# A rewritten front for a fused SSM and ternary feed-forward kernel

## The chip, the cores and the metric

The kernel runs on the 8 cores of one Trainium2 chip, one batch element per core, the same program on each. The metric is the device time of the slowest core in microseconds. A core's engines run side by side and meet at semaphores: TensorE (PE, matmuls), VectorE (DVE), ScalarE (ACT), GpSimd (POOL) and SyncE (SP, which here only issues DMAs).

## The reference, cut to what matters

```python
xn = _layernorm(x, axis=-1)
x = x + _L0_attn_ref(xn, ...) + _L0_ffn_ref(xn, W1, b1, W2, b2)

def _L0_attn_ref(x, log_A, B_param, C_param, D_param, log_dt, ln_gamma, ln_beta, W_out, b_out):
    residual = x
    mu = jnp.mean(x, axis=-1, keepdims=True)
    var = jnp.mean(jnp.square(x - mu), axis=-1, keepdims=True)
    xn = (x - mu) / jnp.sqrt(var + LN_EPS) * ln_gamma + ln_beta
    dt = jnp.exp(log_dt)
    dA = jnp.exp(-jnp.exp(log_A) * dt[:, None])
    dB = B_param * dt[:, None]
    def step(h, u):
        h = dA * h + dB * u[..., None]
        y = jnp.einsum('dn,bdn->bd', C_param, h) + D_param * u
        return (h, y)
    _, ys = jax.lax.scan(step, h0, jnp.swapaxes(xn, 0, 1))
    y = jnp.swapaxes(ys, 0, 1)
    return residual + jnp.einsum('btd,ed->bte', y, W_out) + b_out

def _L0_ffn_ref(x, W1, b1, W2, b2):   # _ternary: -1, 0 or 1, by half the mean of |W|
    h = jax.nn.gelu(jnp.einsum('bsd,fd->bsf', x, _ternary(W1)) + b1, approximate=False)
    return jnp.einsum('bsf,df->bsd', h, _ternary(W2)) + b2
```

Per core: 2048 time steps, 1024 channels, 64 states per channel, 4096 hidden units.

## The kernel before

The decay rates of all states lie close together, so the scan over time is written as a short series: with powers of the difference to a common rate `LAM0`, a chunk of 128 time steps needs four matrices of coefficients within the chunk (`PP`, k = 0 to 3, and an identity, `NU` = 4, for D) and 21 running sums per channel (`S`) for all earlier chunks. Time is cut into M = 16 chunks.

*The front.* SyncE fetches the rows, A (`lA`), B and C (`lBC`), and x. ScalarE forms `dte` (exp of the broadcast log_dt) and exp of A. VectorE makes `wk[0]` to `wk[5]`, each the one before times `lG`. TensorE sums them over the states (`moment`), VectorE multiplies the result by gamma (`mrg`), and TensorE spreads the rows over all partitions (`bc_pair`, four pairs, after a first one for D); ScalarE evicts them as `gm[k]` (`gm_evict`). `moment_columns` turns the same sums into per-channel columns, from which VectorE makes the factors of the state (`mst` and part of `Va`).

*A chunk c.* VectorE takes the statistics (`stats`, `aggregate`), ScalarE the root (`sqrt1`), VectorE the reciprocal and the second variance (`finish_pair`), ScalarE normalises (`normalise`, tile `xn`) and takes a second root (`sqrt2`). TensorE transposes xn into `xT` (`transpose_x`, evicted by `xT_evict`), for the feed-forward part. VectorE makes five products `u[k]` = xn times gm[k] and scales the two tables by the second layernorm's `rstd2`: `cQs` (21 columns) and `PP` (640 columns) (`make_u`). TensorE: `chunk_Q` (the chunk's running sums), `ssm_local` (40 matmuls: five products by eight blocks of channels), `transpose_V` and `ssm_state` (the part from earlier chunks, from `VTs`, evicted by `VT_evict`), both into pY; ScalarE evicts pY as `yT`, TensorE multiplies by W_out (`wout`, 16 matmuls, pW), ScalarE evicts that (`yW_evict`) and GpSimd stores it. Beside it ScalarE sums the absolute values of one W1 piece per chunk (`abs1`).

Every engine's program is written out in order by hand, and an engine never overtakes: the row order of each engine and the semaphores are all that sets the order. x has four tiles, u, yT, VTs, yws and PP two each; pY, pW, pX and pQ are the four PSUM tiles of two banks.

*Behind the chunks.* The mean of |W1| is formed, W1 is quantised, then come four blocks of feed-forward matmuls in (`mm1`) and four out (`mm2`), where TensorE is busy without a break.

## Time and profile before

| | us |
|---|---|
| median of 3 runs (597.66 to 598.51) | 598.28 |
| the profiled execution | 596.93 |
| its span, slowest core (593.6 to 595.0) | 595.0 |
| TensorE busy, share of the span | 576.2, 97% |
| VectorE busy | 268.7, 45% |
| ScalarE busy | 232.4, 39% |

### The profile page before, as it was taken

How to read it: one execution, taken by the hardware profiler on the slowest of the kernel's cores; microseconds unless marked ns; L12 is line 12 of the kernel's file. 1: busy time of each engine (PE TensorE's matmuls, PEld its weight loads, DVE VectorE, ACT ScalarE, POOL GpSimd, SP SyncE). 2: the span in 40 equal slices, each digit the busy share in tenths (PEclk: the TensorE clock that was granted, in tenths of full speed). 3: DMA queues.
4: the chain of work that ended last, by engine and by line, in shares of the span. 5: the costliest groups of instructions: out<-in, count | busy, mean ns of one | idle time of the engine just before them, and what ended most of it. 6: DMA issues, size and time to landing. Idle time of an engine off the chain costs nothing.

```text
span 595.0 us, 9011 instructions; the slowest of 8 cores (593.6 to 595.0 us)
## 1 busy us (share of the span) xinstructions
PE 576.2 (97%) x3450; PEld 294.5 (49%) x3450; DVE 268.7 (45%) x437; ACT 232.4 (39%) x301; POOL 19.2 (3%) x34
## 2 busy tenths in 40 slices
PE   5779999999999999999999999999999999999998
PEld 1467776776444444444444444444444444444445
DVE  6777888864999200000099861132222322222232
ACT  3659999996443777775334344000000000000000
POOL 6000000001000000000000000000000000000000
PEclk9779999999999999999999999999999999999999
DMA  8998989778688455660109971033333333333331
GB/s 199 198 283 284 296 258 316 265 238 286 230 324 268 145 208 213 211 213 0 66 25 307 307 213 80 3 134 114 112 129 137 116 106 107 107 106 107 106 109 69
DMA packets 21769, 104.02 MB, mean 175 GB/s; under 512 B 2998, under 2 KB 3382, under 8 KB 14816
## 3 DMA queue, kind: packets, MB, share of 16 engines
q1 hardware_dynamic: 18148, 92.10, 48.2%
q0 software_dynamic: 3280, 11.27, 6.4%
q8 instruction: 28, 0.46, 0.4%
q10 hardware_dynamic: 300, 0.09, 0.1%
q14 instruction: 13, 0.11, 0.1%
HBM read 89.04 MB, written 16.78 MB: 178 GB/s over the span
## 4 chain that ended last, share of the span: by engine, by line
PE 93%; DVE 2%; issue 2%; ACT 1%; DMA 1%; DVEq 1%; SPq 0%; ACTq 0%
PE pQ L1012 10%; PE pQ L993 9%; PE pY L1012 9%; PE pY L993 9%; PE pW L1012 9%; PE pX L993 9%; PE pW L993 9%; PE pX L1012 9%; PE pW L908 8%; PE pY L884 6%; PE pQ L926 1%; PE pY L891 1%; DMA lBC_s<-abc 1%; PE pX L853 1%; PE pQ L872 1%
## 5 line engine op out<-in xcount | busy, mean ns | idle before, releaser
L1012 PE MATMUL pQ<-w2q,h 128*128 128x512 fp8e4 (+1 forms) x288 | 59.6, 367 | 0.0
L993 PE MATMUL pQ<-xT,w1q 128*128 128x512 bf16 x256 | 57.9, 379 | 0.6 <-DVE w1q L783 0.6
L993 PE MATMUL pY<-xT,w1q 128*128 128x512 bf16 x256 | 57.9, 379 | 0.0
L993 PE MATMUL pW<-xT,w1q 128*128 128x512 bf16 x256 | 57.9, 379 | 0.0
L993 PE MATMUL pX<-xT,w1q 128*128 128x512 bf16 x256 | 57.9, 379 | 0.0
L1012 PE MATMUL pY<-w2q,h 128*128 128x512 fp8e4 x256 | 55.9, 379 | 0.0
L1012 PE MATMUL pW<-w2q,h 128*128 128x512 fp8e4 x256 | 55.9, 379 | 0.0
L908 PE MATMUL pW<-woT,yT 128*128 128x512 bf16 x240 | 54.2, 379 | 0.3 <-ACT yws L548 0.3
L1012 PE MATMUL pX<-w2q,h 128*128 128x512 fp8e4 (+1 forms) x256 | 52.5, 366 | 0.0
L708 DVE TENSOR_TENSOR u<-xn,gm 128x1024 bf16<-128x1024 bf16 x80 | 49.5, 683 | 0.2 <-ACT xn L499 0.2
L1012 PEld LDWEIGHTS pQ<-w2q,h 128*128 128x128 bf16 x288 | 28.1, 97 | 30.7
L884 PE MATMUL pY<-PP,u 128*128 128x128 bf16 x640 | 42.3, 230 | 0.0
L993 PEld LDWEIGHTS pQ<-xT,w1q 128*128 128x128 fp8e4 x256 | 25.0, 98 | 31.0 <-issue 1.1
L1012 PEld LDWEIGHTS pY<-w2q,h 128*128 128x128 bf16 x256 | 25.1, 98 | 30.2
L1012 PEld LDWEIGHTS pW<-w2q,h 128*128 128x128 bf16 x256 | 25.1, 98 | 30.2
L993 PEld LDWEIGHTS pX<-xT,w1q 128*128 128x128 fp8e4 x256 | 25.1, 98 | 30.2
L993 PEld LDWEIGHTS pY<-xT,w1q 128*128 128x128 fp8e4 x256 | 25.0, 98 | 30.2
L993 PEld LDWEIGHTS pW<-xT,w1q 128*128 128x128 fp8e4 x256 | 25.0, 98 | 30.2
L884 PEld LDWEIGHTS pY<-PP,u 128*128 128x128 bf16 x640 | 39.8, 104 | 0.3
L1012 PEld LDWEIGHTS pX<-w2q,h 128*128 128x128 bf16 x256 | 25.1, 98 | 27.0
L908 PEld LDWEIGHTS pW<-woT,yT 128*128 128x128 bf16 x240 | 22.7, 98 | 25.4 <-issue 0.5
L802 DVE TENSOR_REDUCE tot<-ab 128x1 f32<-128x16 f32 x1 | 0.2, 170 | 76.5 <-ACT junk L602 76.5
(132 smaller groups left out, 587.5 us busy)
## 6 DMA issues: line engine op xcount, KB each, us to landing
kr<-w SPq DMA_DIRECT2D x20, 1024.0 KB, 5.8
p<-w SPq DMA_DIRECT2D x13, 1024.0 KB, 7.1
g<-w SPq DMA_DIRECT2D x9, 1024.0 KB, 9.5
gx<-x SPq DMA_DIRECT2D x16, 512.0 KB, 6.7
scr_yw<-yws POOLq DMA_DIRECT2D x16, 512.0 KB, 8.3
xr<-x SPq DMA_DIRECT2D x16, 512.0 KB, 5.9
yr<-scr_yw SPq DMA_DIRECT2D x16, 512.0 KB, 6.7
out<-osb SPq DMA_DIRECT2D x15, 512.0 KB, 3.1
```

Source lines behind the costliest of these rows:

```text
L708: dv.tensor_tensor(u[c % 2][k][:, :], xn[c % 4][:, :], gm[k][:, :], ALU.mult)
L802: dv.tensor_reduce(tot[:, 1:2], ab2[:, :], AX.X, ALU.add).then_inc(s_tot2, 1)
L853: inst = te.transpose(xbank[c % 2][:, b * 128:(b + 1) * 128], xn[c % 4][:, b * 128:(b + 1) * 128], cID[:, :])
L872: inst = te.transpose(vbank[:, i * 128:(i + 1) * 128], Va[c % 2][:, i * 128:(i + 1) * 128], cID[:, :])
L884: te.matmul(pY[:, bs], u[c % 2][k][:, bs], PP[c % 2][:, k * 128:(k + 1) * 128], start=(k == 0 and b == 4 * hb), stop=False)
L891: inst = te.matmul(pY[:, b * 128:(b + 1) * 128], VTs[c % 2][:, (b // 2) * 128:(b // 2 + 1) * 128], wv[b % 2][:, c * 128:(c + 1) * 128], st ...
L908: inst = te.matmul(pO[i][:, hf * 512:(hf + 1) * 512], yT[i % 2][:, b * 128:(b + 1) * 128], woT[:, q:q + 512], start=(b == 0), stop=(b == 7))
L926: inst = te.matmul(pQ[0:NMR, 512:1024], cC[:, k * NMR:(k + 1) * NMR], wk[k][:, :], start=(k == 0), stop=(k == NKX - 1))
L993: inst = te.matmul(pA[n % 8], w1q8[:, f * 1024 + k * 128:f * 1024 + (k + 1) * 128], x3[:, k, :, :], start=(k == 0), stop=(k == 7))
L1012: inst = te.matmul(out_psum(e, n, cs), h[b][:, f * BT + tk * 128:f * BT + (tk + 1) * 128], w2q8[:, f * 1024 + cs.start:f * 1024 + cs.stop] ...
```

## The change

The front is written in another order, and the loop over chunks starts at chunk 2.

- SyncE fetches B and C before A, starts x when these have landed, and issues the tables `PF` and `cQ` itself, between x[0] and x[1] (before, GpSimd did, behind its memsets). `wk[0]` no longer waits for A.
- `moment` is in two groups: the first four (all that the merge needs) into one bank of pQ, the last two into the other, later. Two rows `mrow` and sixteen small matmul passes of `moment_columns` in place of one row and eight passes.
- Statistics are taken in groups [0], [1], [2, 3], [4, 5], ... instead of pairs from 0. Chunk 0 is normalised on VectorE.
- The five broadcasts go to pW, pY, pW, pX, pY. The first SSM goes to pW, the others to pY (`pS`), so `ssm_local(1)` can run before `yT_evict(0)`; `ssm_state(0)` and `ssm_state(1)` come after it.
- Products are signalled one by one, the identity's first; `ssm_local` waits for each, and the tables are scaled before them. For chunks 1, 2 and 3 ScalarE scales `PP` (`scale_PP`).
- 12 and 8 filler matmuls (`keep_clock`) before the moments and before the merge.

```diff
-K_ORDER = [0, 1, NU] + list(range(2, NU))
+K_ORDER = [NU] + list(range(NU))
+GROUPS = [[0], [1]] + [[c, c + 1] for c in range(2, M, 2)]
+    pS = [pW if i == 0 else pY for i in range(M)]
+    pB = [pW, pY, pW, pX, pY]
# SyncE
+                sy.dma_start(lBC[:, :], abc_in.ap()[:, 512:1536]).then_inc(d_abc, 16)
                 sy.dma_start(lA[:, :], abc_in.ap()[:, 0:512]).then_inc(d_lA, 16)
-                sy.dma_start(lBC[:, :], abc_in.ap()[:, 512:1536]).then_inc(d_abc, 16)
-                sy.wait_ge(d_lA, 16)
+                sy.wait_ge(d_abc, 16)
...
+                    if c == 0:
+                        sy.dma_start(PF[:, :], cP_in.ap()).then_inc(d_PF, 16)
+                        sy.dma_start(cQ[:, :], cQ_in.ap()).then_inc(d_tab, 16)
# ScalarE
+                def scale_PP(c):
+                    if c == 1:
+                        ac.wait_ge(d_PF, 16)
+                    ac.wait_ge(s_rs2, GROUP_OF[c] + 1)
+                    if c >= 2:
+                        ac.wait_ge(s_ssm, c - 1)
+                    ac.activation(PP[c % 2][:, :], PF[:, :], AF.Copy, bias=0.0,
+                                  scale=rstd2[:, c:c + 1]).then_inc(s_PP, 1)
# VectorE
+                finish1(0)
+                dv.drain()
+                dv.tensor_scalar(xn[0][:, :], gx[0][:, :], rstd[:, 0:1], sb[:, 0:1],
+                                 ALU.mult, ALU.add).then_inc(s_xn, 1)
...
                 def make_u(c):
                     dv.wait_ge(s_xn, c + 1)
                     if c >= 2:
                         dv.wait_ge(s_ssm, c - 1)
+                    scale_tables(c)
                     for k in K_ORDER:
+                        product(c, k).then_inc(s_u, 1)
...
+                stats_group(1)
+                power(5)
+                finish1(1)
+                stats(2)
                 make_u(1)
+                state_factors()
+                make_V(1)
...
# TensorE
+                    for n, k in enumerate(K_ORDER):
+                        te.wait_ge(s_u, NK * c + n + 1)
+                        for b in range(8):
...
+                te.wait_ge(s_zero, 1)
+                keep_clock(12)
                 te.wait_ge(d_cC, 16)
-                for k in range(NKX):
+                for k in range(NU):
                     moment(k)
...
+                transpose_x(1)
+                moment_columns()
+                chunk_Q(0)
+                ssm_local(1)
+                te.wait_ge(d_we, 32)
                 transpose_V(0)
-                transpose_x(1)
-                chunk_Q(0)
...
+                ssm_state(0)
+                chunk_Q(1)
+                transpose_V(1)
+                ssm_state(1)
+                wout(0)
+                transpose_x(2)
+                transpose_V(2)
+                transpose_x(3)
+                for c in range(2, M):
```

ScalarE before, from the second eviction of yT (chunk 1, first row) to the third (chunk 2, last row); xT is a transposed chunk, sd the root, yws the result of `wout`, rwC a piece of W1:

```order
L541 ACTIVATE yT_86<-pY 128x1024
L509 ACTIVATE xT<-pX 128x1024
L516 ACTIVATE VTs_93<-pQ 128x512
L499 ACTIVATE xn_81<-gx_101,sb,rstd 128x1024
L492 ACTIVATE sd_150<-y_149,cst 128x2
L534 ACTIVATE rwC,ab_155<-rwC 128x2048
L548 ACTIVATE yws_105<-pW 128x1024
L541 ACTIVATE yT_85<-pY 128x1024
```

ScalarE in the changed kernel, from behind the second eviction of yT to the third:

```order
L519 ACTIVATE PP_110<-PF,rstd_152 128x640
L509 ACTIVATE xn_84<-gx_104,sb,rstd 128x1024
L519 ACTIVATE PP_111<-PF,rstd_152 128x640
L528 ACTIVATE xT<-pX 128x1024
L535 ACTIVATE VTs_93<-pQ 128x512
L567 ACTIVATE yws_105<-pW 128x1024
L528 ACTIVATE xT<-pX 128x1024
L553 ACTIVATE rwC,ab_156<-rwC 128x2048
L495 ACTIVATE sd<-mv,cst 128x2
L509 ACTIVATE xn_81<-gx_101,sb,rstd 128x1024
L501 ACTIVATE sd_151<-y_150,cst 128x2
L560 ACTIVATE yT_85<-pY 128x1024
```

Between the two evictions stand six pieces before and eleven now: two scalings of PP, a second normalisation, a second xT and the first root (sd from mv) of a group are added.

TensorE before, from the moment columns (L935) to the first `ssm_local` (L884); L853 transposes xn, L872 transposes V, L862 is `chunk_Q`:

```order
L935 MATMUL pQ<-cCs,mrow 128x12 x4
L843 MATMUL pY<-mrg,sel_126 128x512 x2
L843 MATMUL pW<-mrg,sel_126 128x512 x2
L853 MATMUL pX<-cIDb,xn_81 128x128 x8
L872 MATMUL pQ<-cIDb,Va_95 128x128 x4
L853 MATMUL pX<-cIDb,xn_82 128x128 x8
L862 MATMUL pQ<-cQsb_99,xn_81 128x21 x8
L884 MATMUL pY<-PP_110,u_0_71 128x128 x4
```

TensorE in the changed kernel, from the last moment columns to the first transposition of V; L948 is `ssm_local(1)`, L931 the transposition:

```order
L1001 MATMUL pQ<-cCs,mrowB 128x12
L921 MATMUL pQ<-cQsb_99,xn_81 128x21 x8
L948 MATMUL pY<-PP_111,u_4_80 128x128 x8
L948 MATMUL pY<-PP_111,u_0_76 128x128 x8
L948 MATMUL pY<-PP_111,u_1_77 128x128 x8
L948 MATMUL pY<-PP_111,u_2_78 128x128 x8
L948 MATMUL pY<-PP_111,u_3_79 128x128 x8
L931 MATMUL pQ<-cIDb,Va_95 128x128 x4
```

The first transposition of V stood ahead of all of the SSM; now it stands behind the local parts of chunks 0 and 1, and the moment columns stand behind the local part of chunk 0.

## Rows read from the trace of the kernel before

**Rows 1.** The page, 40 slices of the span, 14.9 us each.

```profile
PE   5779999999999999999999999999999999999998
PEclk9779999999999999999999999999999999999999
```

**Rows 2.** Spans and mean granted clocks of two cores.

```profile
core 2: 593.6 us, clock 0.985
core 6: 595.0 us, clock 0.985
```

**Rows 3.** Timeline: start, duration, engine, line; core 2 first, then core 6.

```profile
48.18 1.02 ACT L541 ACTIVATE yT<-pY 128x1024 bf16<-128x1024 f32 x1 [0.52 <-PE pY L891]
...
49.51 1.02 ACT L541 ACTIVATE yT<-pY 128x1024 bf16<-128x1024 f32 x1 [0.52 <-PE pY L891]
54.84 0.30 ACT L486 ACTIVATE sd<-mv,cst 128x2 f32<-128x2 f32 x1
57.01 0.38 PE L872 MATMUL pQ<-cIDb,Va 128*128 128x128 bf16 x4 [0.20 <-DVE Va L726]
63.94 1.02 ACT L541 ACTIVATE yT<-pY 128x1024 bf16<-128x1024 f32 x1 [0.88 <-PE pY L891]
```

**Rows 4.** DMA issues (last column: us to landing), then the timeline to the merge.

```profile
lBC_s<-abc SPq DMA_DIRECT2D x1, 512.0 KB, 6.1
lA_s<-abc SPq DMA_DIRECT2D x1, 256.0 KB, 3.4
4.90 1.97 SPq L328 DMA_DIRECT2D gx<-x  x4
8.10 0.69 DVE L673 TENSOR_TENSOR lBC_s<-lBC_s,dte 128x512 f32<-128x512 f32 x1 [1.28 <-DMA lBC_s<-abc]
9.71 7.61 PE L926 MATMUL pQ<-wk,cCs 128*12 128x512 f32 x12 [3.77 <-DVE wk L675]
12.15 0.69 DVE L628 BATCH_NORM_STATS2 bns<-gx 128x6 f32<-128x512 f32 x1
17.50 0.68 DVE L692 TENSOR_TENSOR mrg<-pQ,gh 8x512 bf16<-8x512 f32 x1 [1.15 <-PE pQ L926]
```

**Rows 5.** Timeline, pieces of a chunk, by start; the 18.38 row is core 5's.

```profile
5.45 0.58 ACT L473 ACTIVATE dte<-pY 128x512 f32<-128x512 f32 x1
18.38 1.68 PE L935 MATMUL pQ<-cCs,mrow 12*128 12x12 f32 x8
19.18 0.95 PE L935 MATMUL pQ<-cCs,mrow 12*128 12x12 f32 x8
26.00 0.55 DVE L714 TENSOR_SCALAR PP<-PF,rstd 128x640 bf16<-128x640 f32 x1
26.46 3.09 DVE L708 TENSOR_TENSOR u<-xn,gm 128x1024 bf16<-128x1024 bf16 x5
27.03 4.43 PE L884 MATMUL pY<-PP,u 128*128 128x128 bf16 x40
31.25 0.66 PE L891 MATMUL pY<-wv,VTs 128*128 128x128 bf16 x8
34.19 1.24 ACT L499 ACTIVATE xn<-gx,sb,rstd 128x1024 bf16<-128x1024 f32 x1 [0.90 <-DVE y L653]
42.45 1.02 ACT L541 ACTIVATE yT<-pY 128x1024 bf16<-128x1024 f32 x1 [2.55 <-PE pY L891]
46.52 2.39 PE L884 MATMUL pY<-PP,u 128*128 128x128 bf16 x40
```

**Rows 6.** Stretches of core 6: PE busy (instructions), granted clock, DMA; then a wait.

```profile
22.00:31.00 9.00, 7.03 (x67) 0.50 1.01 203
31.50:34.50 3.00, 0.41 (x8) 1.00 1.01 340
35.00:41.00 6.00, 4.98 (x52) 0.50 0.78 227
45.00:60.00 15.00, 14.80 (x172) 1.00 0.96 271
...
35.68 1.01 PE L853 MATMUL pX<-cIDb,xn 128*128 128x128 bf16 x8 [3.78 <-ACT xn L499]
```

More of the change, by code:

```diff
@@ L551, in _ @@
                 gm_evict(0)
-                ac.wait_ge(s_mrg, 1)
-                ac.activation(mrow[0:NMR, :], pQ[0:NMR, 512:1024], AF.Copy, bias=0.0,
-                              scale=1.0).then_inc(s_mev, 1)
+                sqrt1(0)
                 gm_evict(1)
-                sqrt1(0)
                 gm_evict(2)
-                normalise(0)
+                sqrt2(0)
                 gm_evict(3)
                 gm_evict(4)
-                sqrt2(0)
-                normalise(1)
-                xT_evict(0)
+                ac.activation(mrow[0][0:NMR, :], pQ[0:NMR, 512:1024], AF.Copy, bias=0.0,
+                              scale=1.0).then_inc(s_mev, 1)
+                xT_evict(0)
+                sqrt1(1)
+                sqrt2(1)
+                normalise(1)
+                scale_PP(1)
+                ac.wait_ge(s_mrow, 2)
+                ac.activation(mrow[1][0:NMR, :], pQ[0:NMR, 0:512], AF.Copy, bias=0.0,
+                              scale=1.0).then_inc(s_mev, 1)
+                xT_evict(1)
                 VT_evict(0)
-                xT_evict(1)
-                sqrt1(1)
+                yT_evict(0)
+                VT_evict(1)
+                sqrt1(2)
                 normalise(2)
-                sqrt2(1)
-                for c in range(M):
+                sqrt2(2)
+                yT_evict(1)
+                scale_PP(2)
+                normalise(3)
+                scale_PP(3)
+                xT_evict(2)
+                VT_evict(2)
+                yW_evict(0)
+                xT_evict(3)
+                abs1(0)
+                sqrt1(3)
+                normalise(4)
+                sqrt2(3)
+                for c in range(2, M):
                     yT_evict(c)
@@ L683, in _ @@
                 stats(0)
-                dv.drain()
-                power(4)
-                stats(1)
-                dv.drain()
-                power(5)
-                aggregate(0)
                 dv.wait_ge(s_mrow, 1)
@@ L748, in _ @@
+                dv.drain().then_inc(s_u, 1)
+                for k in range(NU):
+                    dv.wait_ge(s_gm, BC_ORDER.index(k) + 1)
+                    product(0, k).then_inc(s_u, 1)
+                stats_group(1)
+                power(5)
+                finish1(1)
+                stats(2)
                 make_u(1)
-                stats(2)
+                state_factors()
+                make_V(1)
                 stats(3)
                 dv.drain()
-                aggregate(1)
@@ L753, in _ @@
-                finish_pair(1)
-                finish_pair2(1)
-                for c in range(M):
-                    if c % 2 == 1 and c // 2 + 2 < 8:
-                        finish_pair(c // 2 + 2)
-                    if c + 1 < M:
+                aggregate(2)
+                finish1(2)
+                make_V(2)
+                make_u(2)
+                stats_group(3)
+                for c in range(1, M):
+                    if c % 2 == 1 and c + 3 < M:
+                        finish1(GROUP_OF[c + 3])
+                    if 3 <= c + 1 < M:
@@ L857, in chunk_Q @@
                 def chunk_Q(c):
-                    te.wait_ge(s_u, c + 1)
+                    te.wait_ge(s_u, NK * c + 1)
                     if c >= 1:
@@ L937, in moment_columns, with keep_clock @@
                     inst.then_inc(s_mom, 1)
+                def keep_clock(n):
+                    for _ in range(n):
+                        te.matmul(pX[:, 512:640], Va[0][:, 0:128], Va[0][:, 0:128],
+                                  start=True, stop=True)
+                te.wait_ge(s_zero, 1)
+                keep_clock(12)
                 te.wait_ge(d_cC, 16)
-                for k in range(NKX):
+                for k in range(NU):
                     moment(k)
-                te.wait_ge(s_exp, 2)
+                te.wait_ge(s_exp, 1)
@@ L953, in _ @@
+                moment(4)
+                ssm_local(0)
+                te.wait_ge(s_gm, 4)
                 te.wait_ge(d_cid, 16)
                 transpose_x(0)
-                transpose_V(0)
-                transpose_x(1)
-                chunk_Q(0)
-                te.wait_ge(s_gm, NU + 1)
-                te.wait_ge(d_we, 32)
-                for c in range(M):
-                    if c >= 1 and c + 1 < M:
+                moment(5)
+                transpose_x(1)
+                moment_columns()
@@ L964, in _ @@
                     ssm_state(c)
+                    if c == 2:
+                        wout(1)
                     if c + 2 < M:
```

209 lines of the change are left out of this document (114 added, 95 removed).

## The prediction

> **What bounds the kernel now.** I read the page first. In its 40 slices TensorE is under nine tenths only in the first three, and only the second and third have a low granted clock [rows 1]. So whatever this change gives or takes must come from the first 45 us. The chain of waits says the same: from `wout(0)` at 43 us on it is matmuls, one behind the other, with short breaks where the weights of the first layer are quantised.
>
> Then I looked for a mark behind which both kernels run the same code. Before ScalarE evicts chunk 2's SSM output (`yT_evict(2)`), both have done the same matmuls except `wout(1)`, and from it on the loops of ScalarE, VectorE and TensorE are the same instructions in nearly the same order. I call its start Y2. It is 49.51 us on core 6 and 48.18 on core 2, and their spans are 595.0 and 593.6 [rows 2, 3]: span minus Y2 is 545.5 and 545.4. A core that reaches Y2 1.3 us earlier ends 1.4 us earlier, so nothing further back absorbs it.
>
> Why it is ScalarE that carries this on: behind Y2 it needs 54.84 - 49.51 = 5.33 us (two evictions, V's eviction, a normalisation, an `abs`) until it takes the root for the next two chunks. VectorE waits for that root with the state update, and TensorE with the transposition of V, which starts at 57.01 and even here waits 0.20 us [rows 3]. So that transposition is at Y2 + 7.5, whatever TensorE had done by then, and the next such eviction at 63.94 = Y2 + 14.4.
>
> **The change, step by step.** *To the merge (`mrg`).* B and C are fetched ahead of A. A's 256 KB landed 3.4 us behind the issue, and B and C, issued second, 6.1 us behind it [rows 4]; issued first at 1.47 they should land at about 5.4, so `lB` is scaled at 5.9 instead of 8.10. The powers come 1.3 us earlier (they now wait for A, 1 us behind B and C), and `stats(0)` at 10.9 instead of 12.15 if x has landed (it was issued at 4.90 before, now 0.5 us later). The merge waits for four moments instead of six: twelve passes took 7.61 us [rows 4]. The first now waits for its constants (issued 2.35, estimated 8), the fourth for `wk3`, and all is done at 12 if the clock is full and near 13.5 at half. The merge then starts at 12.2 instead of 17.50. That is 5.3 us won; 13.7 is the other end.
>
> *From the merge to st(0)*, the end of `ssm_state(0)`, which before comes 14.4 us behind the merge, at 31.9 [rows 4, 5]. Now much that ran side by side is in one line. Variance, `power(4)`, the root and its finish take 2.3 us. The normalisation of chunk 0 on VectorE has no row of its own: the nearest are 0.55 us for 640 columns and 1.24 for 1024 on ScalarE [rows 5], and I take 0.85, so it is done at 15.4. One product and the two tables with their drains give `s_u` at 17.1. Four products at 0.6 each (five took 3.09) are done at 19.6, TensorE with them at 20.1. The transposition of x, its eviction, root and finish of chunk 1 (0.5 + 0.9 + 1.4) put `normalise(1)` at 22.9, done at 24.1. The finish of the table and `scale_PP(1)` (0.9 us; its cost between 0.58 for 512 columns and 1.02 for 1024, which is 0.6 from start to start) let ScalarE evict the second moment row until 25.8. Only then come `moment_columns`, `chunk_Q(0)` and the whole of `ssm_local(1)`, and behind these the first transposition of V. The moment columns are now sixteen passes instead of eight, and eight took 0.95 us at full clock and 1.68 at half, on core 5 [rows 5]: 1.9 or 3.3. `ssm_local` takes 2.25 us from start to start at full clock and 4.2 at half [rows 5]. With 0.3 for `chunk_Q` and 1.5 to 2.1 for transposition, eviction and `ssm_state`, st(0) is at 31.8 at full clock, and at 35.7 at half.
>
> I take the half. The granted clock was 0.50 from 22 to 31 us, where TensorE was busy for 7.03 of 9 us [rows 6]; now it has two transpositions and one moment between 20 and 25.8, so it has less to do there than when it fell. The Trainium skill, TensorE: Matmul & The Clock Gate, section on the HAM clock gate, says that activity releases the clock and idleness takes it back; by that rule the 20 filler matmuls are there to hold 2.4 GHz. They stand at 6 and at 12 us, ahead of the stretch in question, so the rule speaks for the moments alone; were it to hold for all, the sum would be that of the first rival.
>
> *From st(0) to Y2.* ScalarE: `yT_evict(0)`, `VT_evict(1)`, root, finish, `normalise(2)`, second root: 3.9 us, and `yT_evict(1)` starts at 39.6 (35.7 at full clock) instead of 42.45. From there to Y2 it was 7.06 us, 0.52 of it waiting [rows 3, 5]. Now it must do, start to start: yT 0.92, two `scale_PP` 1.2, two normalisations 2.26, two xT 1.82, VT 0.48, yW 0.93, `abs1(0)` 1.89, root with its finish 1.2, second root 0.18: 10.9 us. The row order above shows it: five pieces more than before stand between the two evictions. So what TensorE wins is not passed on; this is the step that decides. At half clock `wout(0)` (3.45 us at full) ends late enough for `xT_evict(2)` to wait, 0 to 1.7 us; I take 0.4. Y2 is 39.6 + 10.9 + 0.4 = 50.9, which is 1.4 us later than 49.51. The ends are 35.7 + 10.9 = 46.6 and 53.5 (merge at 13.7 and the full wait).
>
> *Behind Y2.* TensorE is early: `ssm_local(3)` waits for `yT_evict(2)` (Y2 + 1.0), takes 2.25, `ssm_state` and a transposition follow until Y2 + 4.2, and then it stands idle until Y2 + 7.5, some 3.3 us. Before it stood for 3.78 us ahead of the transposition at 35.68, and the clock, 1.00 from 31.5 to 34.5, was 0.50 from 35 to 41 [rows 6]. What that stretch cost: `ssm_local(1)` in it at 4.2 instead of 2.25 us, with the rest up to 2.9. Now it would be `wout(2)`, on the path. Bounds 0 and 2.9; I take 1.5, since the gap is a little shorter and TensorE has dense work ahead of it. The same skill page, section HAM oscillation, describes just such bursts between waits as paying for the ramp each time; the trace agrees in the one gap it has.
>
> *Edits at nothing.* Tables on the SP queue instead of POOL's: both are needed at 16.4, 9 us behind the issue (the loads of x behind them wait, but `stats(1)` now comes only at 19.6). Single signals for the products: `chunk_Q` and `ssm_local` did not wait for them in the steady state, where TensorE is busy for 14.80 of 15 us [rows 6]. `wout(0)` in pX/pW: the first SSM in pW frees pY for chunk 1, which is what allows `ssm_local(1)` ahead of `yT_evict(0)`; counted above. If one of these covers is gone (`woT`, now behind a later x[1]), `wout(0)` waits 1 to 2 us; that is in the upper end.
>
> **Sum**, against the profiled execution: Y2 +1.4, clock behind it +1.5, so the span is 595.0 + 2.9 = 597.9 and the execution, which lies 1.93 us over its span, 599.8. That execution (596.93) is 1.35 under the median of the runs, so the forecast is 598.28 + 2.9 = 601.2 us.
>
> **Rivals.** *The clock holds* (chance 0.27, faster). The fillers and the earlier dense matmuls keep 2.4 GHz through the front. Y2 is then 46.6 to 47.7 (merge up to 1 us late), the gap costs nothing: 1.8 to 2.9 us less, 595.4 to 596.5. For it: the dense work that the new front has before 20 us, and that the same core had 1.00 from 31.5 to 34.5 with next to nothing to do [rows 6]. Against: the same core at 0.50 from 22 to 31 with more to do than now.
> *Even* (0.19). Y2 at 47 to 48 and the clock lost in the gap, or Y2 at 49.5 with none lost: within 1.2 us of 598.3. It needs half of the half-clock costs not to occur.
> *ScalarE is not the bound and TensorE's lead counts.* TensorE ends `ssm_state(2)` at 43 to 46 instead of 49.4; if the lead were kept it would be 3 to 6 us faster, 592 to 595. Against it stands the fixed distance of 7.5 us behind Y2 [rows 3]; 0.04, inside the chance for faster.
> *The change doesn't do what it says*, as when B and C land no earlier since both share the same transfer engines: the merge at 13.7, and 602.7; it is the upper part of the forecast.
>
> **Chances.** Slower, the forecast, 0.50, its own range 599.5 to 604; faster 0.31; within 0.2% 0.19. 0.2% is 1.2 us, about what a measurement of this kernel tells from no change. The range for all: 595.4 to 603.8, which leaves out the last rival but one and the worst sum of ends.
>
> **What would show it.** Right: the merge near 12.2; `ssm_local(1)` at 4 us or more with a granted clock of 0.5; about 11 us between the second and the third eviction of yT; Y2 near 51; an idle stretch of TensorE of about 3 us that ends with VectorE's Va, and span minus Y2 above 545.5. Wrong: Y2 under 48, a clock of 1.0 from 25 to 35 us, or a transposition of V that comes less than 7 us behind Y2.

## The result: 1.5% slower, and the profile after

| | before | after |
|---|---|---|
| median of the runs | 597.97 us (597.12 to 598.51) | 606.94 us (606.69, 606.94, 607.17) |
| ratio, 95% interval | | 1.0151 [1.0131, 1.0171] |
| the profiled execution | 596.93 us | 606.69 us |
| span of the slowest core | 595.0 | 604.9 |
| span of the middle core | 594.4 | 602.0 |

Executions in which cores of one die ran some per cent longer at a lower granted clock (one of 626.97 us among four here) are left out of every median and ratio in this document. "Middle core" is the median of the eight cores' spans. The forecast was 601.2 us in a range of 595.4 to 603.8: the direction was right, the loss three times as large.

The slices of the page answer to [rows 1]. TensorE was under nine tenths in the first three and in the last; now it is also in the fifth. Its granted clock is low in the second and third, as before, and again in the fifth:

```profile
PE   6689799999999999999999999999999999999998
...
PEclk9769799999999999999999999999999999999999
```

Core 6 is the slowest of both kernels. On VectorE, GpSimd, ScalarE and TensorE it goes so up to the merge (start us, duration, engine, line, what, and in brackets the idle time before and what ended it):

```profile
3.58 3.86 DVE L705 CAST selb<-rows 2x256 bf16<-2x256 f32 x1
...
5.46 1.83 POOL L454 MEMSET wv<- 128x2048 bf16 x1
...
7.40 0.63 ACT L482 ACTIVATE lA_s<-lA_s 128x512 f32<-128x512 f32 x1 [1.66 <-DMA lA_s<-abc]
...
9.91 4.57 PE L991 MATMUL pQ<-wk,cCs 128*12 128x512 f32 x8
...
14.66 0.68 DVE L724 TENSOR_TENSOR mrg<-pQ,gh 8x512 bf16<-8x512 f32 x1 [1.22 <-PE pQ L991]
```

The cast of `selb` took 3.86 us and ended 0.15 us behind GpSimd's second memset (the row shown; the first ran from 3.71). `lBC` had landed 4.2 us behind its issue at 1.47, but VectorE could not scale it before 7.36. From there VectorE works without a break (lB, `wk[0]`, A, `lG`) until the powers start at 9.99; before they started at 9.97. ScalarE waits for A until 7.40 (6.37 to 9.29 on the eight cores); before it took the same exp at 4.91. Where A was there by 7.96, on seven cores, the powers start at 9.98 or 9.99 all the same, so it is VectorE's row behind the cast that sets them; only on core 7, where both loads came late, do they start at 11.30. The merge starts at 14.66, and at 14.7 to 16.7 on the eight cores; before at 16.3 to 17.5.

From the merge to the third eviction of yT, which is Y2 of the forecast:

```profile
16.97 0.81 DVE L731 TENSOR_SCALAR xn<-gx,rstd,sb 128x1024 bf16<-128x1024 f32 x1
...
19.83 4.42 PE L948 MATMUL pW<-PP,u 128*128 128x128 bf16 x40 [0.93 <-DVEq L799]
...
25.21 1.02 ACT L528 ACTIVATE xT<-pX 128x1024 bf16<-128x1024 bf16 x1 [4.65 <-PE pX L912]
...
27.51 1.23 ACT L509 ACTIVATE xn<-gx,sb,rstd 128x1024 bf16<-128x1024 f32 x1
...
30.61 0.57 PE L1001 MATMUL pQ<-cCs,mrowA 12*128 12x12 f32 x2 [0.77 <-ACT mrowB L585]
...
33.59 0.58 PE L1001 MATMUL pQ<-cCs,mrowB 12*128 12x12 f32 x2
...
34.33 4.43 PE L948 MATMUL pY<-PP,u 128*128 128x128 bf16 x40
...
39.28 0.60 ACT L535 ACTIVATE VTs<-pQ 128x512 bf16<-128x512 bf16 x1 [7.91 <-PE pQ L931]
...
40.02 0.61 PE L955 MATMUL pW<-wv,VTs 128*128 128x128 bf16 x8 [0.84 <-ACT VTs L535]
...
44.65 1.00 ACT L560 ACTIVATE yT<-pY 128x1024 bf16<-128x1024 f32 x1
...
56.42 1.00 ACT L560 ACTIVATE yT<-pY 128x1024 bf16<-128x1024 f32 x1
```

Both `ssm_local(0)` and `ssm_local(1)` take 4.4 us, against 2.39 at full clock [rows 5] (3.7 to 4.2 on the other cores, where the clock is at half for a part of each), and the second stands behind sixteen passes of moment columns (30.61 to 34.17, eight rows like the two shown). Only then comes V's first transposition: ScalarE had waited 7.91 us for it. The third eviction starts at 56.42; it was 49.51 [rows 3].

Behind Y2 TensorE waits once for `Va`, on every core. On core 6 the clock falls behind this wait; on the other seven it stays at 1.00 until 75 us. Core 6, and then the stretch on core 6 and on core 0:

```profile
64.22 0.59 PE L931 MATMUL pQ<-cIDb,Va 128*128 128x128 bf16 x4 [3.16 <-DVE Va L793]
...
65.03 5.83 PE L972 MATMUL pW<-woT,yT 128*128 128x512 bf16 x15 [0.22 <-issue]
```

```profile
64.00:70.00 6.00, 5.56 (x16) 0.51 0.94 300
```

```profile
64.00:70.00 6.00, 6.00 (x79) 1.00 1.00 341
```

Span minus Y2 is 548.5 on core 6 and 546.1 to 546.8 on the others (545.4 to 546.0 before). On core 6 the 3.0 us all lie between Y2 and the eviction of chunk 5: 24.5 us, where the other cores take 21.7 and all cores took 21.4 before; 2.4 of them are `wout(2)` at half clock, 5.83 us for some 3.4. From the eviction of chunk 5 on core 6 takes 524.0, as before (524.0 to 524.6). The other seven have their 0.6 to 1.3 us mostly behind that eviction (524.5 to 525.1). a1 below, with the same code there, has 524.0 on all eight cores, so this part isn't the change's.

What ScalarE did in these stretches shows how long the line in front of it has become. Busy time of ScalarE on core 6, before and after (stretch, its length, busy, granted clock of TensorE, DMA share, GB/s):

```profile
20.00:30.00 10.00, 7.80 (x11) 0.55 1.04 191
30.00:40.00 10.00, 5.57 (x8) 0.67 0.86 270
40.00:50.00 10.00, 7.03 (x9) 0.92 0.94 264
50.00:60.00 10.00, 9.54 (x13) 1.00 0.99 273
```

```profile
20.00:30.00 10.00, 4.02 (x8) 0.67 1.01 200
30.00:40.00 10.00, 1.97 (x3) 0.54 0.57 161
40.00:50.00 10.00, 7.93 (x11) 0.83 0.48 164
50.00:60.00 10.00, 8.98 (x13) 1.00 0.91 279
```

From 20 to 40 us ScalarE did 13.4 us of work before and 6.0 after, although three scalings of PP and a moment row were added to what it must do by Y2. From 50 to 60 us it is busy for 9.5 and 9.0 of 10 us and has little room to catch up; but nor has TensorE, which is busy for 14.80 of 15 us there [rows 6]. These rows don't tell which of the two keeps the loss.

### The profile page after: what moved, and what is told of

It reads as the page before. It is cut to its first block, busy times and chain, and to the rows that moved or that the text cites. A ratio compares the mean times of both kernels' runs of the same rounds, so it can differ in the third digit from the quotient of the medians.

```text
span 604.9 us, 9158 instructions; the slowest of 8 cores (601.0 to 604.9 us)
## 1 busy us (share of the span) xinstructions
PE 581.8 (96%) x3463; PEld 298.9 (49%) x3478; DVE 271.5 (45%) x441; ACT 234.6 (39%) x306; POOL 18.3 (3%) x32
## 4 chain that ended last, share of the span: by engine, by line
PE 89%; ACT 3%; DVE 2%; DMA 2%; issue 2%; DVEq 1%; ACTq 0%; POOLq 0%
PE pQ L1100 10%; PE pQ L1081 9%; PE pY L1100 9%; PE pX L1081 9%; PE pW L1100 9%; PE pW L1081 9%; PE pY L1081 9%; PE pX L1100 9%; PE pW L972 7%; PE pY L948 4%; DMA scr_yw<-yws 2%; PE pX L912 1%; PE pY L955 1%; PE pQ L991 1%; PE pW L948 1%
## 5 line engine op out<-in xcount | busy, mean ns | idle before, releaser
L948 PE MATMUL pY<-PP,u 128*128 128x128 bf16 x600 | 37.9, 225 | 0.1
L948 PEld LDWEIGHTS pY<-PP,u 128*128 128x128 bf16 x600 | 35.6, 101 | 0.4 <-issue 0.2
```

What stands on the lines that cost most here:

```text
L948: te.matmul(pS[c][:, bs], u[c % 2][k][:, bs], PP[c % 2][:, k * 128:(k + 1) * 128], start=(n == 0 and b % 4 == 0), stop=False)
```

## The experiments

Medians, and the ratio to the kernel before, measured beside each. The middle core is taken over all runs of a kernel; before it is 594.5 to 594.9, and the slowest core about 1 longer.

| kernel | us | ratio, 95% | middle core |
|---|---|---|---|
| the change | 606.94 | 1.0151 [1.0131, 1.0171] | 601.9 |
| a1 memsets behind the cast | 604.33 | 1.0107 [1.0082, 1.0133] | 600.2 |
| a2 no fillers | 605.60 | 1.0134 [1.0114, 1.0154] | 601.0 |
| a3 PP on VectorE | 607.52 | 1.0168 [1.0149, 1.0187] | 602.7 |
| a4 V(0) inside ssm_local(1) | 604.40 | 1.0113 [1.0094, 1.0132] | 601.8 |
| c1 V(0) before ssm_local(1) | 606.23 | 1.0144 [1.0129, 1.0159] | 603.3 |
| c2 columns in the wait | 600.11 | 1.0040 [1.0027, 1.0054] | 597.5 |
| d1 abs1(0) late | 604.78 | 1.0120 [1.0105, 1.0135] | 601.9 |
| e4 fillers in the gap | 606.01 | 1.0137 [1.0121, 1.0153] | 602.1 |
| b1 before, four moments first | 599.53 | 1.0031 [1.0019, 1.0044] | 594.8 |
| e3 the same, rows first | 600.47 | 1.0046 [1.0031, 1.0062] | 596.4 |
| e1 = a1 + c2 + d1 | 600.91 | 1.0047 [1.0029, 1.0065] | 597.3 |
| e2 = e1, statistics(1) early | 603.60 | 1.0091 [1.0075, 1.0107] | 598.0 |
| f1 V early in all chunks | 608.84 | 1.0190 [1.0173, 1.0207] | 606.3 |
| f2 = c2 + f1 | 604.68 | 1.012, two runs, no interval | 602.0 |
| f3 = e1 + f1 | 605.84 | 1.0142 [1.0127, 1.0157] | 602.4 |
| f4 = f3, x(0) first | 604.65 | 1.0121 [1.0105, 1.0138] | 601.5 |
| g1 = c2 + V(4) early | 599.37 | 1.0029 [1.0018, 1.0041] | 596.3 |
| g2 = e1 + x(0) first + V(4) early | 598.96 | 1.0016 [1.0007, 1.0025] | 594.5 |

**The cast and the fillers (a1, a2).**

```diff
 # GpSimd, a1
                 gp.memset(Va[1][:, :], 0.0).then_inc(s_zero, 1)
+                gp.wait_ge(s_rD, 1)
                 gp.memset(wv[0][:, :], 0.0)
 # TensorE, a2
-                keep_clock(12)
-                keep_clock(8)
```

> The changed kernel with one edit: GpSimd's two wv memsets wait until VectorE has cast selb. Theory (memsets of GpSimd hold back VectorE's cast, 3.86 us instead of about 1): the cast takes 1.2 us or less, lBC is scaled at about 6 instead of 7.36, the merge starts 1 to 2 us earlier, Y2 too, 605 to 606 us. Rival (the cast waits for something else, or another wait ends last ahead of the merge): cast still near 3.8 us or merge still near 15 us, time 607.

> The changed kernel without its 20 filler matmuls. Theory (they stand on the path ahead of the first moment and lift the clock too late to help): the first moment starts at 8.9 instead of 9.9, merge 0.5 to 1 us earlier or the same, time 606 to 607.5. Rival (they hold the clock for the moments and the first SSM): the eight moment passes take over 5.5 us, merge 1 us later, time 608 or more.

a1 on core 6, the same rows:

```profile
3.59 0.34 DVE L706 CAST selb<-rows 2x256 bf16<-2x256 f32 x1
...
8.15 0.63 ACT L483 ACTIVATE lA_s<-lA_s 128x512 f32<-128x512 f32 x1 [2.40 <-DMA lA_s<-abc]
...
10.15 2.26 DVE L701 TENSOR_TENSOR wk<-wk,lG 128x512 f32<-128x512 f32 x3
```

The cast takes 0.34 us once no memset runs beside it. But the powers (`wk` times `lG`) start at 10.15, where in the change they started at 9.99: now they wait for A, which landed at 8.15. On the eight cores A lands at 6.58 to 9.39 and the powers start at 8.62 to 11.39, about 10 in the middle. So the held cast hid a second delay. The merge is at 14.97 (median over the cores; 15.64 in the change), but six kernels below whose code is the change's up to the merge (a3, a4, c1, c2, d1, e4) have it at 14.96 to 15.23: that the free cast wins anything at the merge is not shown, and the two intervals of the time just overlap. The fillers changed nothing that can be told: the intervals with and without them overlap, and the clock falls at 17.5 to 21 us without them and at 18.5 to 21 with them.

**Which order behind the merge (a3, a4, c1, c2).**

```diff
 # a3: scale_PP(2), scale_PP(3) removed from ScalarE; VectorE:
-                    if c == 0 or c >= 4:
+                    if c != 1:
                         dv.tensor_scalar(PP[c % 2][:, :], ...
 # a4: in ssm_local(1), behind its third product
+                        if c == 1 and n == 2:
+                            te.wait_ge(d_we, 32)
+                            transpose_V(0)
 # c1, TensorE
                 chunk_Q(0)
-                ssm_local(1)
                 te.wait_ge(d_we, 32)
                 transpose_V(0)
                 ssm_state(0)
+                ssm_local(1)
 # c2, TensorE; on ScalarE the eviction of mrow[1] goes from behind
 # scale_PP(1) to behind sqrt1(1), ahead of sqrt2(1)
-                transpose_x(1)
                 moment_columns()
+                transpose_x(1)
```

> The changed kernel with the scaling of PP for chunks 2 and 3 on VectorE. Theory (ScalarE's row between the second eviction of yT and the third sets Y2): that stretch is shorter by the two scalings, 1.4 us, so 11.2 becomes 9.8 and the time 605.5. Rival (TensorE or VectorE holds it): the stretch stays over 10.8 us and the time at 607, or goes up as VectorE's products come 0.55 us later.

> The changed kernel with the first transposition of V inside the local SSM of chunk 1, behind three of its five products. Theory (the serial line from the moment columns to the first state matmuls is on the path): V's eviction then lies beside matmuls, ssm_state(0) starts straight behind the local SSM, and it and Y2 come 1 us earlier (transposition 0.4 still there, eviction with its two semaphores 0.9 gone), 606 us. Rival (Y2 is set by other work of ScalarE): ssm_state(0) earlier but Y2 and the time the same, 607.

> Built on the changed kernel: TensorE transposes V(0) and does ssm_state(0) ahead of ssm_local(1) instead of behind it. If the late st(0) is what delays ScalarE, yT(0) starts 2.5 to 3.5 us earlier (near 37 us instead of 40) and the third eviction of yT follows by 2 to 3 us: 602 to 604.5 us in all. Rival, that the pieces of ScalarE between the second and third eviction and the root behind them set the time whatever TensorE does: yT(0) earlier, but the second eviction waits for ssm_local(1) at 43 to 44 and nothing reaches the end, 606 to 607.

> Built on the changed kernel: ScalarE evicts the second moment row before the second root and normalise(1), and TensorE does the sixteen passes of moment columns before it transposes x(1), in the time in which it waits for xn(1). If the columns (3.55 us at half clock) stand on the path to st(0), yT(0) starts 2 to 3 us earlier and the kernel takes 603 to 605 us. Rival: the products of chunk 1, done 3 us behind their start, take the columns' place as the wait, and under 1 us is won: 605.5 to 607.

c2 is the result of the study: 6.8 us off the time by moving sixteen matmuls of 12 columns, and the eviction that they wait for. Core 6 of c2:

```profile
26.06 0.36 PE L1001 MATMUL pQ<-cCs,mrowA 12*128 12x12 f32 x2 [0.83 <-ACT mrowB L582]
...
27.61 0.36 PE L1001 MATMUL pQ<-cCs,mrowB 12*128 12x12 f32 x2
...
28.74 3.83 PE L948 MATMUL pY<-PP,u 128*128 128x128 bf16 x40
...
32.88 0.60 ACT L535 ACTIVATE VTs<-pQ 128x512 bf16<-128x512 bf16 x1 [3.20 <-PE pQ L931]
...
34.33 1.02 ACT L560 ACTIVATE yT<-pW 128x1024 bf16<-128x1024 f32 x1 [0.85 <-PE pW L955]
```

The columns stand at 26.06 to 27.97 in TensorE's wait for xn(1), and since the clock is full there they take 1.9 us instead of 3.56 (1.9 on all eight cores, 3.2 to 3.6 in the change). `ssm_local(1)` follows at 28.74 instead of 34.33. It wins on both sides: TensorE is busy in a stretch in which it stood idle, and the clock comes back inside `ssm_local(1)` (3.83 us). yT(0) comes 4.7 us earlier (median over the cores 35.5, was 40.2) and Y2 4.6 (50.9, was 55.5). Forecast were 2 to 3. The middle core wins 4.4 us; the rest of the 6.8 is the slowest core, which in the change's runs is at 604.9 to 605.5, each time a core with the lowest mean clock (0.977). What makes up the other 2.3 us by which Y2 is still later than before (48.6) no run separates.

a3 took 1.5 us of ScalarE's work out of the stretch between the second and third eviction. On three cores the stretch is 10.1 us, where the change had 11.2, near the 9.8 that was forecast; on the others it is 11.6 to 11.8, and the time is not shorter. a4 brought Y2 forward by 0.9 us (54.6), as forecast, and took 2.5 us off the time, more than forecast, but only at the slowest core: the middle one is at 601.8, as in the change. What became of both gains stands with d1 below. c1 went as its rival said: yT(0) at 36.4 to 38.6, but yT(1) then waits for `ssm_local(1)` until 43.2 to 46.6.

**Behind the third eviction (d1, e4, f1).**

```diff
 # d1, ScalarE
                 xT_evict(3)
-                abs1(0)
                 sqrt1(3)
+                yT_evict(2)
                 normalise(4)
                 sqrt2(3)
+                abs1(0)
 # e4, TensorE, ahead of transpose_V(4)
+                    if c == 3:
+                        for _ in range(36):
+                            te.matmul(pQ[:, 768:896], cID[:, :], cID[:, :], ...)
 # f1, VectorE, for even c; make_V(c + 2) no longer behind finish1
                         make_u(c + 1)
+                        make_V(c + 2)
                         stats_group(GROUP_OF[c + 4])
```

> Built on the changed kernel: ScalarE takes the root of chunks 4 and 5 and evicts yT(2) ahead of abs1(0), which comes behind the second root. In the changed kernel TensorE had finished chunk 2's SSM 4.5 us before ScalarE evicted it. If ScalarE's eleven pieces are what turns the late front into the whole loss, the third eviction starts near 51 us instead of 55.3 and V's transposition for chunk 3 some 2 to 3 us earlier: 603 to 604.5 us. Rival: ScalarE gives the 1.9 us back in the next chunks, since the piece is only moved: 606 to 607.

> Built on the changed kernel: 36 filler matmuls (128 columns, some 2 us) in TensorE's wait of 3 us ahead of the transposition of V(4), 7.8 us behind the third eviction of yT. If the clock that is lost there on one to three cores is what separates the slowest core from the rest (span minus third eviction 548.5 against 546.4), no core shows 0.5 from 60 to 70 us and the kernel takes 604.5 to 605.5 us. Rival: what stands ahead of this wait decides and the fillers change nothing: 606.5 to 607.5.

> Built on the changed kernel: VectorE makes V for chunks 3, 4, 6, 8, ... (make_V) ahead of the statistics and the finish of the next pair of chunks instead of behind them. If TensorE's wait of 3.0 to 3.2 us for Va behind the third eviction of yT is VectorE's order and costs what it lasts, that wait is gone, span minus third eviction falls from 546.4 to about 543.5, and the kernel takes 603 to 604.5 us. Rival: TensorE then waits for the next thing (xn or the eviction of yT) and at most 1 us is won, 605.5 to 607.

d1 brought Y2 forward by 4.2 us (51.3, was 55.5), and span minus Y2 grew from 546.5 to 550.5. The middle core did not change at all; the slowest lost 2 us less, which puts the time between the theory and its rival. The rival said that the piece is only moved. That is most of it, but not all: the next eviction of yT comes 9.8 us behind Y2 instead of 6.4, and the one behind it 9.7 us later instead of 8.3, because the clock falls on all eight cores of d1 behind the wait for `Va`. The same holds for a3 and a4. Profiled executions, medians over the cores, with the number of cores whose clock is at half somewhere between Y2 and 75 us:

| kernel | Y2 | Y2 to the eviction of chunk 5 | from there to the end | cores |
|---|---|---|---|---|
| before | 48.6 | 21.4 | 524.1 | 0 |
| the change | 55.5 | 21.7 | 524.6 | 1 |
| a3 | 56.3 | 24.1 | 524.2 | 7 |
| a4 | 54.6 | 23.2 | 524.0 | 8 |
| d1 | 51.3 | 26.4 | 524.0 | 8 |
| c2 | 50.9 | 21.7 | 524.2 | 1 |
| e4 | 56.2 | 21.7 | 524.2 | 0 |
| g2 | 46.8 | 25.2 | 524.0 | 6 |

Core 0 of a4, in this stretch:

```profile
64.00:67.00 3.00, 3.00 (x9) 0.50 0.99 339
```

So the 0.9 us that a4 won ahead of Y2 went back behind it as 1.5 us of half clock, and the 1.1 us that a3 won on three cores in the same way. A gain ahead of this wait was paid for by the clock behind it. An order with a4's or d1's edit and e4's fillers was not run.

e4 did to the clock what was expected. The same stretch that had 0.51 on core 6 of the change, on core 1 of e4, with Y2 at 56.25:

```profile
64.00:70.00 6.00, 5.97 (x66) 1.00 0.96 305
```

No core shows half clock from 60 to 70 us, and span minus Y2 is 545.7 to 546.8 on seven cores and 547.9 on one (546.1 to 546.8 and 548.5 in the change); the 547.9 have their excess behind chunk 5 (526.2). So the clock in this gap costs a core on which it falls 2.8 us (24.5 for 21.7). In the time of the whole kernel it is 0.9 of the nine microseconds, with intervals that overlap: not shown to be above nothing.

f1 removed the wait for `Va` and made the kernel slower than theory and rival had it. TensorE's waits from 45 to 200 us, core 0, in the change and in f1 (line, releaser, us in total, times, longest):

```profile
PE pQ L931 <- DVE Va L793: 3.8, 4, 3.2
```

```profile
PE pW L977 <- ACT yws L567: 10.4, 6, 2.0
```

The 3.2 us are gone, and six waits of together 10.4 us stand in their place, for the eviction of `wout`'s result (one of 0.6 us in the change). With V made first, the statistics come later; the root on ScalarE waits for them (9.9 us in four waits, none such in the change), and the eviction is queued behind the root.

**The part that could stand alone (b1, e3).** Built on the kernel before: merge after four moments and ahead of `stats(1)`, second row, sixteen passes, state factors behind `make_u(0)`; otherwise the order, and pairs and loads, as before.

```diff
 # b1, TensorE
-                for k in range(NKX):
+                for k in range(NU):
                     moment(k)
...
                 bc_pair(pY, 2)
+                moment(4)
+                moment(5)
                 te.wait_ge(s_gm, 3)
                 bc_pair(pW, 3)
+                moment_columns()
 # e3: moment(5) behind bc_pair(pW, 3), moment_columns() behind
 # transpose_x(0), both mrow evictions behind gm_evict(4)
```

> Built on the kernel before: only the merge after four moments instead of six (two rows mrow, sixteen passes of moment columns, the state's factors behind the first products); order, statistics in pairs, PSUM tiles and loads stay as they were. If it is the new order behind the merge that costs the time, this part alone brings the merge from 17.2 to about 14.7 us and most of that reaches the third eviction of yT: it starts near 46 us instead of 48.2 to 49.6, and the kernel is 1.5 to 3 us faster than before (595 to 596.5). Rival: the sixteen passes and the second row cost what the merge wins, or TensorE's clock falls in the gap in return: 597.5 to 600.

> As the kernel before with the merge after four moments, but moments 4 and 5 stand around the fourth pair of broadcasts and the moment columns behind the transposition of x(0), so that the broadcast rows are evicted without a break. In the first form the cores at half clock had the fourth pair behind 3.6 us of moments. If that was what the half clock cost, the slowest cores reach the third eviction of yT near 48 instead of 52.2, and the kernel takes 594.5 to 596.5 us. Rival: the columns then keep V's transposition and with it ssm_local(0) waiting on those cores: 597.5 to 599.5.

The merge is at 14.1 to 16.1 us here (median 15.4), with A fetched first: no later than in the change. So no gain of fetching B and C first is to be seen; b1 also has GpSimd's memsets where the kernel before has them, and no run changed the order of the loads alone. The time goes as the rival said. The cores split by the clock; the merge and the first two of the sixteen passes on core 4 and core 6:

```profile
14.30 0.68 DVE L689 TENSOR_TENSOR mrg<-pQ,gh 8x512 bf16<-8x512 f32 x1 [0.85 <-PE pQ L928]
...
20.26 0.36 PE L938 MATMUL pQ<-cCs,mrowA 12*128 12x12 f32 x2 [0.34 <-ACT mrowB L558]
```

```profile
15.71 0.68 DVE L689 TENSOR_TENSOR mrg<-pQ,gh 8x512 bf16<-8x512 f32 x1 [1.59 <-PE pQ L928]
...
23.74 0.57 PE L938 MATMUL pQ<-cCs,mrowA 12*128 12x12 f32 x2
```

Core 4 has full clock until 22.5 and a span of 592.9, less than any core of the profiled execution before; core 6 is at half from 18 and has 597.6. Since the slowest core counts, the kernel is 0.3% slower although its middle core is level. Moving the moments (e3) made the middle core 1.6 us slower and the time no better: the same passes then stood at half clock on the slow cores (24.89 to 28.48 on core 2).

**Sums and a version to beat both (e1, e2, f2, f3, f4, g1, g2).**

```diff
 # e2 on e1: VectorE
                 stats(0)
+                stats(1)
                 dv.wait_ge(s_mrow, 1)
 # (aggregate(1) behind aggregate(0), finish1(1) directly behind the
 # products of chunk 0, x[1] fetched ahead of PF and cQ; on ScalarE
 # sqrt1(1) to normalise(1) ahead of xT_evict(0))
 # f4 and g2, TensorE
-                ssm_local(0)
                 te.wait_ge(s_gm, 4)
                 te.wait_ge(d_cid, 16)
                 transpose_x(0)
+                ssm_local(0)
 # g1 and g2, VectorE: f1's move for chunk 4 only
+                        if c == 2:
+                            make_V(4)
```

> Built on the changed kernel, three orders mended at once: GpSimd's large memsets behind VectorE's cast of selb, the moment columns in TensorE's wait for xn(1), and on ScalarE the root of chunks 4 and 5 and yT(2) ahead of abs1(0). If the loss is three delays in a row that don't cover each other (2.1, 6.7 and 2.2 us off the median when undone one by one), their sum holds: 596 us, 594.5 to 597.5. Rival: they overlap, since ScalarE's pieces catch up what TensorE wins: 598 to 600, no better than the columns alone.

> As the kernel with the three orders mended, and chunk 1's statistics ahead of the merge (x[1] fetched ahead of the tables), its root, finish and normalisation directly behind the five products of chunk 0, so that normalise(1) no longer waits for the transposition of x(0) behind the first SSM. If this wait (4.65 us of ScalarE) is on the path, normalise(1) starts near 23.5 us instead of 26 to 27.5, and the kernel is 2 to 3.5 us faster than with three orders mended, 592 to 594.5 us, and so faster than the kernel before. Rival: x[1] lands after the merge's moments are done, and the merge is later by as much (0.5 to 1.5 us): no more than 1 us is won.

> As the kernel with the moment columns in the wait for xn(1), with VectorE's new order of make_V. If the two delays lie one behind the other, 600.2 less about 3: 596.5 to 598 us, level with the kernel before or just under it. Rival: what is won in front is absorbed at the wait for the normalised chunk 4, 599 to 600.5.

> As the kernel with three orders mended, with VectorE's new order of make_V. There the lead that the third eviction of yT had over the changed kernel was lost again by the transposition of V(4). If VectorE's order is what took it, 595.5 to 597.5 us and faster than before; if ScalarE's next pieces take it, 599 to 601.

> As the one before, with the transposition of x(0) ahead of the first ssm_local on TensorE, so that ScalarE's eviction of it and the root for chunk 1 don't stand behind the first SSM. If ScalarE's 4.65 us of waiting there are on the path, normalise(1) starts about 1.5 to 2 us earlier (25 us on a core with the merge at 15) and the kernel is 1 to 2 us faster than the one before. Rival: VectorE's statistics of chunk 1, done at 23.8, are the next wait and the gain is under 0.7 us.

> As the kernel with the moment columns in the wait for xn(1), and only V for chunk 4 made directly behind the products of chunk 3; from chunk 5 on VectorE's order is that of the changed kernel. With the new order in all chunks TensorE's wait of 3.2 us for Va was gone but six waits of up to 2 us for the eviction of wout's result (10.4 us) came with it. If those belong to the later chunks, this kernel wins the 3 us without them: 596.5 to 598 us, level with the kernel before or under it. Rival: the wait is handed on to the eviction of yT or of wout's result in the same two chunks, 599.5 to 601.

> As the kernel with three orders mended, with the transposition of x(0) ahead of the first ssm_local and V for chunk 4 alone made early. By the same reasoning 600.9 less 3 for the wait and less 0.9 for the transposition: 595.5 to 597.5 us, faster than the kernel before by a little. Rival as for the other: 599 to 601.

e1: no sum. It is level with c2 alone, as the rival said. e2: the rival in kind, but worse than priced: 2.7 us slower than e1, where at most 1 us of gain was left to it. It shows what fetching order can't settle. VectorE on core 2 and on core 4:

```profile
17.03 0.69 DVE L667 BATCH_NORM_STATS2 bns<-gx 128x6 f32<-128x512 f32 x1 [2.72 <-DMA gx<-x]
...
18.23 0.66 DVE L728 TENSOR_TENSOR mrg<-pQ,gh 8x512 bf16<-8x512 f32 x1
```

```profile
12.45 0.68 DVE L667 BATCH_NORM_STATS2 bns<-gx 128x6 f32<-128x512 f32 x1
...
13.63 0.66 DVE L728 TENSOR_TENSOR mrg<-pQ,gh 8x512 bf16<-8x512 f32 x1
```

x[1] landed before 12.5 us on core 4 and at 17.03 on core 2, which has the merge at 18.23 for it. f2 and f3 repeat f1's loss on a better front (4.6 and 4.9 us slower than c2 and e1), outside both of the times that each was given. f4: 1.2 us less than f3, within overlapping intervals. g1: the 3 us wait was not won, as the rival said. On its core 0:

```profile
PE pW L975 <- ACT yws L567: 3.2, 2, 2.7
...
PE pQ L934 <- DVE Va L793: 0.6, 3, 0.2
```

one wait of 2.7 us for `yws` stands where c2 waited 3.1 for `Va`; the time is 0.7 us less, within overlapping intervals. g2 is the best of the new orders and still 0.16% [0.07, 0.25] behind the kernel before. No kernel of the study beats that.

## Why the forecast had the direction and not the size

On the profiled core 6 the forecast span was 597.9 and the measured one 604.9. The 7.0 us lie in its steps so:

| step | forecast | measured | miss |
|---|---|---|---|
| to the merge | 12.2 | 14.66 | 2.5 |
| merge to st(0) | 23.5 | 25.98 | 2.5 |
| st(0) to Y2 | 15.2 | 15.78 | 0.6 |
| behind Y2 | 547.0 | 548.5 | 1.5 |

*To the merge: this step failed first, in its mechanism.* The forecast had the powers 1.3 us earlier than before, at 8.7, bound by A, which was to land 1 us behind B and C. B and C did land early (4.2 us behind the issue), as forecast. But the powers started at 9.99, no earlier than before: VectorE was held by the cast of `selb` until 7.44 and then had four operations in a row to do. GpSimd's memsets, moved beside this cast, were not weighed at all. And where the cast is free (a1) A, at 8.15 on this core, is as late: it was priced as landing at 6.4. That is 1.3 of the 2.5 us; the rest are the moments, done 4.7 us behind the first power, not 3.5. 2.8 us were won at the merge, not 5.3. The rival "the change doesn't do what it says" has 13.7 for the merge, nearer and still too low, but for another reason than the one that was found.

*Merge to st(0): the order was read rightly, the clock in half of it.* The forecast had `moment_columns` and all of `ssm_local(1)` ahead of V's first transposition, at half clock, and that part was right: from the end of the second row's eviction to st(0) 9.9 us forecast, 10.2 measured. It took full clock for the first SSM, though, 3.0 us where it measured 4.42. The transposition of x(0), `normalise(1)` and the second row stand behind it, as the forecast had them, so that normalise(1) came 12.9 us behind the merge, not 10.7. That is 2.2 of the 2.5 us. It priced the columns rightly (3.3, and 3.56 measured), so they are no part of the miss. c2 shows instead that their place is most of the loss itself: 4.6 of the 6.9 us that Y2 lost (48.6 to 55.5, median of the cores).

*Normalisation on VectorE* 0.85 (0.81 measured), *scale_PP* 0.6 from start to start (0.72): right.

*St(0) to Y2: right in size, 10.9 + 0.4 us between the second and third eviction (11.77 measured, 11.2 on most cores), not shown as "the step that decides".* Passing the eviction ahead (d1) made the stretch some 4 us shorter, and taking two pieces away (a3) 1.1 us shorter on three cores, and neither brought the middle core forward: behind Y2 the moved piece and the half clock took it back. That the work of ScalarE as a whole decides is not shown either: a3 lightens it by 1.5 us and wins nothing. (The upper end of Y2 is added up 0.2 too low: the merge at 13.7 and the full wait give 53.7. Nothing hangs on it.)

*Behind Y2: the gap right (3.16 us, forecast 3.3), its cost by clock too low on the slowest core: 3.0 us for 1.5, its upper bound (2.9) and not the middle.* That is the third part of the miss, and chance has a hand in it: in this execution the clock fell on one core of eight, and each of the other two compared runs has such cores too (mean clock 0.977, spans 604.7 to 605.5). The Trainium skill, TensorE: Matmul & The Clock Gate, section HAM oscillation, was cited for bursts between waits paying the ramp each time; here the trace agrees on core 6 and on none of the other seven, which wait as long, and e4 shows the same gap without the fall. The gap alone, at full clock, costs next to nothing: 21.7 us from Y2 to the eviction of chunk 5, 21.4 before. The cause of the wait was given as ScalarE's root; f1 shows that VectorE's order makes it and that ScalarE's eviction follows directly if it is removed.

*Edits at nothing:* the tables, `woT` and single signals show no wait of their own in the trace of after. *The clock holds:* refuted, 0.50 begins at 18.5 to 21 us on all cores. But it was no new loss on most of them: between 5 and 75 us cores 0 to 3 are at half clock for some 10 us, where seven of the eight cores before were for 17. *TensorE's lead counts:* not tested, since the lead never came about (`ssm_state(2)` ends at 52.1, not at 43 to 46); d1, f1 and g1 show what takes its place.

One part of the miss is no mechanism: the forecast's 1.35 us between the profiled execution and the median did not recur (606.69 against 606.94).

What stays open: which engine keeps the loss in the loop, ScalarE or TensorE; why A lands at 6.4 us on one core and at 9.3 on another; and whether some order of the new front would be faster than before. g2 has Y2 at 46.8, 1.8 us ahead of the kernel before, and loses it behind Y2 (25.2 for 21.4), where it has d1's moved piece and half clock on six cores. g2 with `abs1(0)` in its old place, or with fillers in the gap, was not run. Its middle core is level with before and its time is not, so the spread of the cores counts as well; no experiment took that spread away.

## What to carry to other kernels

Where two engines are both busy for more than nine tenths of the time, as TensorE and ScalarE are behind the front here, what the front loses is not made up later, and a reordering that removes one engine's wait tends to hand it on (f1, g1, d1). Put small matmuls into waits of TensorE that are there anyway, and not in front of the step that others wait for (c2). Look at the granted clock behind each wait before and after an edit: a gain ahead of a wait can be lost to half clock behind it (a3, a4). With eight cores the slowest counts, so an order whose steps depend on when a load lands or the clock falls loses by its spread even where its middle core is level.

## What was unexpected of the hardware

A VectorE cast of 2 rows of 256 columns, fp32 to bf16, took 0.27 to 0.34 us alone (a1, eight cores), 1.13 beside the end of one GpSimd memset and 3.86 beside two, ending 0.14 to 0.15 us behind them. The rows of the kernel before, core 6:

```profile
2.80 1.80 POOL L439 MEMSET wv<- 128x2048 bf16 x1
3.00 0.68 DVE L668 TENSOR_TENSOR rD<-rows 2x512 bf16<-2x512 f32 x1 [1.55 <-DMA rows<-rows]
...
3.61 1.13 DVE L669 CAST selb<-rows 2x256 bf16<-2x256 f32 x1
```

The product ahead of the cast (0.68) ran beside a memset in both kernels and took the same. The Trainium skill, SBUF — State Buffer, section "SBUF: two separate sides", calls the port pair that VectorE and GpSimd share an exclusive lock that goes to whoever starts first. The trace agrees that the cast is blocked and not slowed in part; it differs in that the cast's record starts 0.13 us ahead of the memset and that it did not get in between the two, though records on GpSimd are rough.

The loads' landing spreads widely between cores in the first 20 us: x[1] from before 12.5 (core 4 of e2) to 17.03 us (core 2) in one execution, A from 6.37 to 9.29 in the change.

The sixteen passes of 12 columns in fp32 take 1.9 us at full clock (c2) and 3.56 at half (the change, core 6): even matmuls as small as these nearly double with the clock.
